# A graph network's node stage: the update's residual is added by TensorE, gamma is multiplied by VectorE, GpSimd keeps one addition

## The chip, the cores and the metric

The kernel runs on one core of a Trainium2 chip. The metric is the device time of one execution in microseconds. The kernel before took 1600.88 us, the median of three runs (1598.96 to 1605.73).

## The reference

Two layers of a graph network on 50,000 nodes of 128 features and 12,500 edges sorted by destination. The first is an attention layer over four edge types; the second passes messages along the edges, averages them at each node and updates the node. Each ends in a layer norm. All is fp32.

```python
x = _layernorm(x + _L0_gnn_ref(...))           # attention over 4 edge types
# second layer, for each node:
agg = segment_sum(msgs, dst) / clip(cnt, 1)    # zero where no edge ends
upd = relu(concat([x, agg]) @ uW1 + ub1) @ uW2 + ub2
upd = upd + x                                  # the update's residual
L1  = (upd - mean) * rsqrt(var + eps) * gamma + beta
x   = _layernorm(x + L1)
```

Most nodes have no edge that ends there. For them the attention layer is a product with W_self and a bias, and `agg` is zero, so both layers need only the node's own row.

## The kernel before, in words

The kernel has five stages, one after the other: constants (to about 43 us), the node stage (to about 730 us), scans over the edges' runs, the first layer on the edges, and the second layer on the edges (the edge stage here, from about 1300 us). The node stage computes both layers for all 50,000 rows as if they had no edge; the edge stages then overwrite the rows that have one. The change lies in the node stage. Beside the node work, that stage also gathers the rows of the edges' ends (four gathers for the sources, four for the destinations in each loop turn, L583), transposes them and forms their attention logits.

Rows are taken in groups of 4 x 128 (98 groups; two groups are loaded and stored together, 512 KB). The group's steps form a pipeline: every engine runs the same written-out order of steps, four (k = 0 to 3) in one loop turn, and in step k works on groups of different age. `at(turn, k, offset)` gives the group that is `offset` steps old. The engines meet only through semaphores; there is no planner. `need(eng, sem, value)` is a wait that is left out while its value is not positive.

TensorE's order in a step is: V (L613 and L615, the update's second product with w_u2 and its bias, into the one bank pV, for the group five steps old), U (L622, the first product, four steps old), S (L628 and L630, x times W_self plus x, into one of two banks pS), T (L639, transposes of x_in), X (L646, transposes of x1 into pX), then in two steps of four the transposes of gathered rows (L653), and in the fourth the logits (L660, L662). ScalarE's order is hid_t from pU with relu (L674), the square root of a batch of variances (L399), x_t from pT (L682), x1_t from pX (L687), x1 from pS scaled by the inverse deviation (L695), copies of the gathered rows (L702, L703) and the output rows (L445).

The rows x1 are the first layer norm's result, written by ScalarE. VectorE's `tail_add` (L410) adds pV and x1 into a buffer v; GpSimd's `tail_gamma` (L440) multiplies v by gamma into w, and its `tail_residual` (L435) forms xb = x1 + beta. One step later VectorE's `tail_scale` (L426, four instructions) forms w times the inverse deviation plus xb, which is the second layer norm and the outer residual. `stats` (L376) takes the statistics of the three layer norms of different groups: NORM1 from pS, NORM2 from v, NORM3 from w. The 12 x 6 numbers of a step are combined in one batch by L383, L384, L389 and L394; ScalarE takes the root (L399), VectorE the inverse (L405). VectorE puts these short instructions between the statistics, so that they need no wait: L410, L383, L384, one statistic, L389, one statistic, L394, two statistics of NORM2, three of NORM1, L405, L426, L416, the last of NORM1, four of NORM3.

GpSimd's order in a step is: indices for the gathers (L577, k = 2 and 3), `tail_residual`, four gathers (k = 2 and 3), `tail_gamma`. SyncE issues the loads of x_in and the stores of x1 and of the output.

The edge stage has a tail of its own on the same helpers, where TensorE already adds the residual (L1376, xd_t times the identity, after L1374 in each of four column blocks), VectorE multiplies the bank by gamma (L1458), and GpSimd only issues gathers and scatters.

Of the kernel before, what the change touches and what calls it, by code (L numbers as in the profile page):

```python
# [6 lines left out]
P = 128  # L7
QUAD = 4
# [32 lines left out]
def build(nc, x, src, dst, edge_attr, edge_type, W_rel, a_src_rel, a_dst_rel, b_rel, W_self, W_cross,  # L41
# [34 lines left out]
    with whole:  # L76
# [281 lines left out]

        ADD, SCALE, OUT = 5, 6, 7
        NORM1, NORM2, NORM3 = 0, 1, 2  # L360
        t_v, t_w, t_xb, t_y, t_nm, t_out = [sem("t_" + s) for s in ("sum", "gamma", "residual", "scaled", "shift", "out")]
        b_st = [sem(f"b_stats{i + 1}") for i in range(3)]
        b_half, b_spread, b_mv, b_sd, b_rs = [sem("b_" + s) for s in ("halves", "spread", "means", "deviation", "inverse")]
        BATCHES = GROUPS + SCALE

        def tail_buffers(tag, ctx):
            return {
                "v": sb(f"{tag}_v", [P, 2, QUAD, F], F32, ctx), "w": sb(f"{tag}_w", [P, 4, QUAD, F], F32, ctx),
                "xb": sb(f"{tag}_xb", [P, 2, QUAD, F], F32, ctx), "st": sb(f"{tag}_st", [P, 2, 3, QUAD, 6], F32, ctx),
                "mid": sb(f"{tag}_mid", [P, 3, QUAD, 2], F32, ctx), "mv": sb(f"{tag}_mv", [P, 2, 3, QUAD, 2], F32, ctx),  # L370
                "sd": sb(f"{tag}_sd", [P, 3, QUAD], F32, ctx), "rs": sb(f"{tag}_rs", [P, 2, 3, QUAD], F32, ctx),
                "nm": sb(f"{tag}_nm", [P, 2, QUAD], F32, ctx)}
# [31 lines left out]
            dve.wait_ge(b_sd, n + 1)  # L404
            dve.reciprocal(B["rs"][:, slot], B["sd"][:, :, :]).then_inc(b_rs, 1)  # L405

        def tail_add(dve, g, B, pV, c_V, count, x1_rows):
            need(dve, t_w, g.n - 1)
            dve.wait_ge(c_V, count)
            dve.tensor_tensor(B["v"][:, g.slot % 2], split(pV[:, :]), x1_rows, ALU.add).then_inc(t_v, 1)  # L410

        def tail_shift(dve, g, n, slot, B):

# [20 lines left out]
            need(pool, t_y, g.n - 1)  # L434
            pool.tensor_tensor(B["xb"][:, g.slot % 2], x1_rows, along(beta_b), ALU.add).then_inc(t_xb, 1)  # L435

        def tail_gamma(pool, g, B):
            need(pool, t_out, g.n - 3)
            pool.wait_ge(t_v, g.n + 1)
            pool.tensor_tensor(B["w"][:, g.slot], B["v"][:, g.slot % 2], along(gamma_b), ALU.mult).then_inc(t_w, 1)  # L440

        def tail_out(act, g, slot, B, out_rows):
            act.wait_ge(t_nm, g.n + 1)
            for j in range(QUAD):
# [18 lines left out]
        with ExitStack() as ctx:  # L463
            x_in = sb("x_in", [P, 2, 8 * F], F32, ctx)
            x_t = sb("x_t", [P, 2, GROUP], F32, ctx)
            x1 = sb("x1", [P, 2, 8, F], F32, ctx)
            x1_t = sb("x1_t", [P, 2, GROUP], F32, ctx)
            hid_t = sb("hid_t", [P, 2, GROUP], F32, ctx)
            o_out = sb("o_out", [P, 2, 8, F], F32, ctx)
            B = tail_buffers("n", ctx)  # L470
# [55 lines left out]
            with nc.Block() as block:  # L526
# [46 lines left out]
                @block.gpsimd  # L573
                def _(pool):
                    def indices(e, half):
                        need(pool, e_T, 2 * e + half - 1)
                        pool.tensor_copy(e_idx[:, 4 * half:4 * half + 4],  # L577
                                         (idx_src, idx_dst)[half][:, bass.ds(e * QUAD, QUAD)]).then_inc(e_ix, 1)
                        pool.wait_ge(e_ix, 2 * e + half + 1)

                    def gather(half):
                        for j in range(4 * half, 4 * half + 4):
                            pool.indirect_dma_start(e_rows[:, j, :], None, x[:, :],  # L583
                                                    bass.IndirectOffsetOnAxis(ap=e_idx[:, j:j + 1], axis=0)).then_inc(e_got[half], 16)

                    pool.memset(B["st"][:, :, :, :, :], 0.0).then_inc(c_zero, 1)

                    for half in range(2):
                        indices(0, half)
                        gather(half)  # L590

                    def step(turn, k):
                        ahead = has_edges(turn + 1) and k >= 2
                        if ahead:
                            indices(turn + 1, k - 2)
                        g = at(turn, k, ADD)
                        if g.real:
                            pool.wait_ge(c_x1, g.n + 1)
                            tail_residual(pool, g, B, rows_of(x1, g))
                        if ahead:  # L600
                            gather(k - 2)
                        if g.real:
                            tail_gamma(pool, g, B)
                    steps(pool, step)

                @block.tensor
                def _(pe):
                    def step(turn, k):
                        g = at(turn, k, ADD)
                        if g.real:  # L610
                            pe.wait_ge(c_hid, g.n + 1)
                            need(pe, t_v, g.n)
                            pe.matmul(pV[:, :], ones_b[:, :], along(u2b3), start=True, stop=False)  # L613
                            for j in range(QUAD):
                                ins = pe.matmul(pV[:, j * F:(j + 1) * F], hid_t[:, g.slot % 2, j * P:(j + 1) * P],  # L615
                                                w_u2[:, :], start=False, stop=(j == QUAD - 1))
                            ins.then_inc(c_V, 1)
                        g = at(turn, k, 4)
                        if g.real:
                            pe.wait_ge(c_x1t, g.n + 1)  # L620
                            need(pe, c_hid, g.n)
                            pe.matmul(pU[:, :], w_u1x[:, :], x1_t[:, g.slot % 2, :], start=True, stop=True).then_inc(c_U, 1)  # L622
                        g = at(turn, k, 1)
                        if g.real:
                            pe.wait_ge(c_xt, g.n + 1)
# [42 lines left out]
                def _(act):  # L668
                    def step(turn, k):
# [13 lines left out]
                        g = at(turn, k, 3)  # L683
                        if g.real:
                            act.wait_ge(c_X, g.n + 1)
                            need(act, c_U, g.n - 1)
                            act.copy(x1_t[:, g.slot % 2, :], pX[:, :]).then_inc(c_x1t, 1)  # L687
                        g, (n, slot, _) = at(turn, k, 2), batch(turn, k, 1)
                        if g.real:
                            act.wait_ge(b_rs, n + 1)  # L690
                            need(act, s_x1[g.slot // 2], 16 * g.turn)
                            need(act, t_xb, g.n - 3)
                            need(act, t_v, g.n - 3)
                            for j in range(QUAD):
                                ins = act.activation(rows_of(x1, g)[:, j, :], pS[g.slot % 2][:, j * F:(j + 1) * F], ACT.Copy,  # L695
                                                     scale=B["rs"][:, slot, NORM1, j:j + 1])
                            ins.then_inc(c_x1, 1)
# [13 lines left out]
                def _(dve):  # L711
                    dve.wait_ge(c_zero, 1)

                    def step(turn, k):
# [6 lines left out]
                        if real:  # L721
                            need(dve, b_half, 2 * (n - 1))
                        if a.real:
                            tail_add(dve, a, B, pV, c_V, a.n + 1, rows_of(x1, a))
                        if had:
                            for norm, offset in ((NORM1, 2), (NORM2, ADD + 1), (NORM3, SCALE + 1)):
                                g = at(turn, k, offset)
# [1 line left out]
                                    dve.wait_ge(b_st[norm], g.n + 1)  # L729
                            batch_halves(dve, before, old, B)  # L730
                        if a.real:
                            dve.wait_ge(t_v, a.n + 1)
                            stats(dve, B["v"][:, a.slot % 2], B["st"][:, slot, NORM2], (0,))
                        if had:
                            batch_spread(dve, before, old, B)
                        if a.real:
                            stats(dve, B["v"][:, a.slot % 2], B["st"][:, slot, NORM2], (1,))
                        if had:
                            batch_variance(dve, before, old, B)
                        if a.real:  # L740
                            stats(dve, B["v"][:, a.slot % 2], B["st"][:, slot, NORM2], (2, 3)).then_inc(b_st[NORM2], 1)
                        if b.real:
                            dve.wait_ge(c_S, b.n + 1)
                            stats(dve, split(pS[b.slot % 2][:, :]), B["st"][:, slot, NORM1], (0, 1, 2))
# [771 lines left out]
```

## Time and profile before

| what | value |
|---|---|
| unprofiled runs | 1600.88 us median (1598.96, 1600.88, 1605.73) |
| profiled execution | span 1603.6 us; its own time is not listed apart from the runs', one of which, 1605.73 us, lies 2.1 us above this span |
| busy share of the span | PE 71%, PEld 51%, DVE 86%, ACT 52%, POOL 62% |
| DMA | 147.24 MB, mean 92 GB/s |
| L583 gathers, POOL | 200 issues, 982 ns mean each |
| L440, POOL | 98 of 1273 ns mean |
| L435, POOL | 98 of 1268 ns mean |
| L389, DVE, node stage | 104 of 1351 ns mean, 12 elements a partition |

PE is TensorE's matmuls, PEld its weight loads, DVE VectorE, ACT ScalarE, POOL GpSimd, SP SyncE. A group row gives the line, engine and operation, the tiles out<-in (shapes, partitions x elements), the count, then busy time in us and the mean of one in ns, then the engine's idle time just before and what ended most of it. A row of one line or tile gives the shortest, median and longest in ns, and the first and last start in us. A timeline row gives the start and length in us, then what ran; instructions on one engine overlap a little, since each row holds its whole passage through the engine. A row of a stretch gives each engine's busy us and count, then TensorE's granted clock (1.00 is 2.4 GHz), the DMA share and GB/s. An fp32 matmul stands as two rows, a transpose as one.

### The profile page before, as it was taken

The numbers are of one execution on the slowest core, as the hardware profiler recorded it, in microseconds if no ns is written. First come the engines' busy times: TensorE is split into PE (matmuls) and PEld (weight loads), VectorE is DVE, ScalarE is ACT, GpSimd is POOL, SyncE is SP. The second block draws the span as 40 slices with busy tenths as digits, with TensorE's granted clock in tenths as the row PEclk, the third lists the DMA queues.
The fourth block names the chain that finished last, engine by engine and source line by source line (L and its number), as shares of the span: only waits on it lengthen the run. The fifth ranks groups of instructions, "written<-read, shape, count | busy, mean of one in ns | idle before, by whom it ended". The sixth has DMA issues, their size and how long they took to land. (4 is left out here: it accounts for less than half of the span.)

```text
span 1603.6 us, 25921 instructions
## 1 busy us (share of the span) xinstructions
PE 1131.2 (71%) x6280; PEld 825.1 (51%) x6280; DVE 1373.1 (86%) x3980; ACT 837.8 (52%) x1888; POOL 991.7 (62%) x1026
## 2 busy tenths in 40 slices
PE   0678787887888787861138778778778209999880
PEld 0566666666666565641125555556555105565550
DVE  3499999999999999998977999999999715877672
ACT  0567677777777776763104565555655202333331
POOL 1676767676767676740001677777777754777775
PEclk9988989998989998975559998999999658999996
DMA  3533434343434343422000111111111143444321
GB/s 59 164 114 134 141 132 142 132 142 131 144 131 144 127 147 119 153 68 67 2 13 21 36 41 50 46 38 54 41 47 41 33 114 106 124 128 131 115 64 35
DMA packets 80092, 147.24 MB, mean 92 GB/s; under 512 B 14342, under 2 KB 42923, under 8 KB 80038
## 3 DMA queue, kind: packets, MB, share of 16 engines
q1 hardware_dynamic: 63122, 114.70, 21.9%
q0 software_dynamic: 16304, 31.62, 7.0%
q8 instruction: 19, 0.31, 0.1%
q10 hardware_dynamic: 616, 0.35, 0.1%
q14 instruction: 31, 0.25, 0.1%
HBM read 77.05 MB, written 71.27 MB: 92 GB/s over the span
## 5 line engine op out<-in xcount | busy, mean ns | idle before, releaser
L583 POOL DMA_INDIRECT e_rows<-in_x_dram,e_idx x200 | 196.3, 982 | 54.9 <-issue 41.8
L622 PE MATMUL bank<-x_t,w_u1x 128*128 128x512 f32 x196 | 129.3, 746 | 104.2 <-ACT x_t L687 103.5
L435 POOL TENSOR_TENSOR n_xb<-x,beta_b 128x512 f32<-128x512 f32 x98 | 124.3, 1268 | 113.9 <-DVE n_w L426 78.4
L445 ACT ACTIVATE o_out<-n_w,n_nm,n_rs 128x128 f32<-128x128 f32 x392 | 164.9, 521 | 12.4 <-DVE n_nm L416 11.4
L1026 PE MATMUL bank<-w_rel,s_t 128*128 128x512 f32 x200 | 111.8, 665 | 56.6 <-DVE val L1093 48.7
L389 DVE SCALAR_TENSOR_TENSOR n_mid<-n_mid 128x12 f32<-128x12 f32 x104 | 140.5, 1351 | 0.2
L440 POOL TENSOR_TENSOR n_w<-n_v,gamma_b 128x512 f32<-128x512 f32 x98 | 124.7, 1273 | 25.2 <-DVE n_v L410 24.3
L630 PEld LDWEIGHTS bank<-w_self_id,x_t 128*128 128x128 f32 x784 | 123.3, 224 | 19.1 <-issue 14.6
L1210 POOL TENSOR_TENSOR ent<-ent 128x512 f32<-128x512 f32 x100 | 124.6, 1262 | 12.6 <-DVE ent L1102 10.6
L1227 POOL DMA_INDIRECT x_rows<-x_e,put_ix x100 | 113.9, 1139 | 29.1 <-issue 26.9
L630 PE MATMUL bank<-w_self_id,x_t 128*128 128x128 f32 x784 | 121.7, 307 | 0.0
L1342 POOL DMA_INDIRECT xs_r<-x_rows,get_ix x100 | 102.0, 1020 | 28.7 <-issue 26.6
L1347 POOL DMA_INDIRECT out_dram<-o_e,out_ix x100 | 100.8, 1008 | 29.5 <-issue 27.4
L399 ACT ACTIVATE n_sd<-n_mv,eps_col 128x12 f32<-128x12 f32 x104 | 32.6, 313 | 162.5 <-DVE n_mv L394 162.4
L426 DVE SCALAR_TENSOR_TENSOR n_w<-n_w,n_rs,n_xb 128x128 f32<-128x128 f32 x392 | 113.6, 352 | 4.1 <-issue 1.5
L1189 DVE TENSOR_TENSOR_SCAN rel_t<-same_g,tails,bank 128x512 f32<-128x512 f32 x96 | 114.9, 1257 | 0.9 <-PE bank L1033 0.9
L695 ACT ACTIVATE x<-bank,n_rs 128x128 f32<-128x128 f32 x392 | 113.6, 388 | 2.3 <-DVE n_rs L405 0.3
L376 DVE BATCH_NORM_STATS2 n_st<-bank 128x6 f32<-128x128 f32 x392 | 94.0, 279 | 19.1 <-PE bank L630 19.0
L999 POOL COPY d_t<-dst_t 128x512 f32 (+1 forms) x25 | 17.7, 710 | 148.7 <-POOLq L808 118.8
L615 PEld LDWEIGHTS bank<-w_u,hid_t 128*128 128x128 f32 x784 | 106.1, 196 | 3.0
L1078 ACT COPY ent<-bank 128x408 f32<-128x408 f32 x100 | 49.8, 498 | 110.1 <-PE bank L1054 108.0
L615 PE MATMUL bank<-w_u,hid_t 128*128 128x128 f32 x784 | 105.9, 279 | 0.0
(249 smaller groups left out, 3334.8 us busy)
## 6 DMA issues: line engine op xcount, KB each, us to landing
x_in<-in_x_dram SPq DMA_DIRECT2D x49, 512.0 KB, 4.0
x_rows<-x SPq DMA_DIRECT2D x48, 512.0 KB
out_dram<-o_out SPq DMA_DIRECT2D x48, 512.0 KB
same_g<-same_run SPq DMA_DIRECT2D x25, 256.0 KB, 3.6
reached_rows<-x_e SPq DMA_DIRECT2D x25, 256.0 KB, 2.4
more_h<-more_of_run SPq DMA_DIRECT2D x25, 256.0 KB
rcnt_h<-inverse_count SPq DMA_DIRECT2D x25, 256.0 KB
xl_r<-reached_rows SPq DMA_DIRECT2D x25, 256.0 KB
```

Of the source, the lines that this page charges most:

```text
L389: dve.scalar_tensor_tensor(mid[:, :, :, 1], mid[:, :, :, 0], F / 4.0, mid[:, :, :, 0], ALU.mult, ALU.mult).then_inc(b_spread, 1)
L426: ins = dve.scalar_tensor_tensor(w, w, B["rs"][:, slot, NORM2, j:j + 1], xb_rows[:, j, :], ALU.mult, ALU.add)
L435: pool.tensor_tensor(B["xb"][:, g.slot % 2], x1_rows, along(beta_b), ALU.add).then_inc(t_xb, 1)
L440: pool.tensor_tensor(B["w"][:, g.slot], B["v"][:, g.slot % 2], along(gamma_b), ALU.mult).then_inc(t_w, 1)
L445: ins = act.activation(out_rows[:, j, :], B["w"][:, g.slot, j, :], ACT.Identity, bias=B["nm"][:, g.slot % 2, j:j + 1], scale=B["rs"][:, sl ...
L583: pool.indirect_dma_start(e_rows[:, j, :], None, x[:, :], bass.IndirectOffsetOnAxis(ap=e_idx[:, j:j + 1], axis=0)).then_inc(e_got[half], 16)
L615: ins = pe.matmul(pV[:, j * F:(j + 1) * F], hid_t[:, g.slot % 2, j * P:(j + 1) * P], w_u2[:, :], start=False, stop=(j == QUAD - 1))
L622: pe.matmul(pU[:, :], w_u1x[:, :], x1_t[:, g.slot % 2, :], start=True, stop=True).then_inc(c_U, 1)
L630: ins = pe.matmul(to[:, j * F:(j + 1) * F], x_t[:, g.slot % 2, j * P:(j + 1) * P], w_self_id[:, :], start=False, stop=(j == QUAD - 1))
L1189: dve.tensor_tensor_scan(rel_t[:, r, :], same_g[:, g.slot, :], pM[r][:, :], start, ALU.mult, ALU.add).then_inc(f_scan, 1)
L1210: pool.tensor_tensor(dest, en[:, :, a, 0:F], en[:, :, b, 0:F], ALU.add).then_inc(done, 1)
L1227: pool.indirect_dma_start(x1_dram[:, :], bass.IndirectOffsetOnAxis(ap=put_ix[:, v.slot, j:j + 1], axis=0), x1_e[:, v.slot, j, :], None, bo ...
```

## The change

Five things change, all in the node stage. The product with w_u2 is followed in each column block by a product of x1_t (the transposed rows of x1, which ScalarE makes for U anyway) with the identity, so that pV holds update plus residual. VectorE multiplies pV by gamma straight into w, in the place where it added x1. The NORM2 statistics read pV and not v; the buffer v and its semaphore go. GpSimd's multiplication goes. x1_t gets four slots in place of two, since it is read one step later, and three waits name other semaphores; TensorE fills pV again only when both the multiplication and the NORM2 statistics of the group before are done.

```diff
-        def tail_add(dve, g, B, pV, c_V, count, x1_rows):
-            need(dve, t_w, g.n - 1)
+        def tail_gamma(dve, g, B, pV, c_V, count):
+            need(dve, t_out, g.n - 3)
             dve.wait_ge(c_V, count)
-            dve.tensor_tensor(B["v"][:, g.slot % 2], split(pV[:, :]), x1_rows, ALU.add).then_inc(t_v, 1)
+            dve.tensor_tensor(B["w"][:, g.slot], split(pV[:, :]), along(gamma_b), ALU.mult).then_inc(t_w, 1)
...
-        def tail_gamma(pool, g, B):
-            need(pool, t_out, g.n - 3)
-            pool.wait_ge(t_v, g.n + 1)
-            pool.tensor_tensor(B["w"][:, g.slot], B["v"][:, g.slot % 2], along(gamma_b), ALU.mult).then_inc(t_w, 1)
...
-            x1_t = sb("x1_t", [P, 2, GROUP], F32, ctx)
+            x1_t = sb("x1_t", [P, 4, GROUP], F32, ctx)
...
@@ GpSimd's step
-                        if g.real:
-                            tail_gamma(pool, g, B)
@@ TensorE's step
-                            need(pe, t_v, g.n)
+                            need(pe, t_w, g.n)
+                            need(pe, b_st[NORM2], g.n)
                             pe.matmul(pV[:, :], ones_b[:, :], along(u2b3), start=True, stop=False)
                             for j in range(QUAD):
-                                ins = pe.matmul(pV[:, j * F:(j + 1) * F], hid_t[:, g.slot % 2, j * P:(j + 1) * P],
-                                                w_u2[:, :], start=False, stop=(j == QUAD - 1))
+                                pe.matmul(pV[:, j * F:(j + 1) * F], hid_t[:, g.slot % 2, j * P:(j + 1) * P],
+                                          w_u2[:, :], start=False, stop=False)
+                                ins = pe.matmul(pV[:, j * F:(j + 1) * F], x1_t[:, g.slot, j * P:(j + 1) * P],
+                                                ident[:, :], start=False, stop=(j == QUAD - 1))
...
-                            pe.matmul(pU[:, :], w_u1x[:, :], x1_t[:, g.slot % 2, :], start=True, stop=True).then_inc(c_U, 1)
+                            pe.matmul(pU[:, :], w_u1x[:, :], x1_t[:, g.slot, :], start=True, stop=True).then_inc(c_U, 1)
@@ ScalarE's step
-                            need(act, c_U, g.n - 1)
-                            act.copy(x1_t[:, g.slot % 2, :], pX[:, :]).then_inc(c_x1t, 1)
+                            need(act, c_V, g.n - 3)
+                            act.copy(x1_t[:, g.slot, :], pX[:, :]).then_inc(c_x1t, 1)
...
-                            need(act, t_v, g.n - 3)
+                            need(act, c_X, g.n - 3)
@@ VectorE's step
-                            tail_add(dve, a, B, pV, c_V, a.n + 1, rows_of(x1, a))
+                            tail_gamma(dve, a, B, pV, c_V, a.n + 1)
...
-                            dve.wait_ge(t_v, a.n + 1)
-                            stats(dve, B["v"][:, a.slot % 2], B["st"][:, slot, NORM2], (0,))
+                            stats(dve, split(pV[:, :]), B["st"][:, slot, NORM2], (0,))
...
-                            stats(dve, B["v"][:, a.slot % 2], B["st"][:, slot, NORM2], (1,))
+                            stats(dve, split(pV[:, :]), B["st"][:, slot, NORM2], (1,))
...
-                            stats(dve, B["v"][:, a.slot % 2], B["st"][:, slot, NORM2], (2, 3)).then_inc(b_st[NORM2], 1)
+                            stats(dve, split(pV[:, :]), B["st"][:, slot, NORM2], (2, 3)).then_inc(b_st[NORM2], 1)
```

## Rows read from the trace of the kernel before

**Rows 1.** The page's first line.

```profile
span 1603.6 us, 25921 instructions
```

**Rows 2.** Busy time by stretch: the node stage, and part of the edge stage.

```profile
60.00:720.00 660.00, 534.27 (x3314) 419.60 (x3312) 645.89 (x2316) 482.55 (x1262) 442.03 (x434) 0.90 0.38 132
1350.00:1480.00 130.00, 124.71 (x615) 76.96 (x614) 99.74 (x307) 48.78 (x109) 96.87 (x114) 0.99 0.43 127
```

**Rows 3.** Single lines: L389 in both stages, then L410 (min/median/max ns).

```profile
L389 DVE SCALAR_TENSOR_TENSOR n_mid<-n_mid x104: 145/1124/4381, 43.8 to 726.4; 128x12 f32<-128x12 f32 x104
L389 DVE SCALAR_TENSOR_TENSOR e_mid<-e_mid x31: 171/172/242, 1304.7 to 1575.0; 128x12 f32<-128x12 f32 x31
...
L410 DVE TENSOR_TENSOR n_v<-bank,x x98: 666/673/692, 70.5 to 717.2; 128x512 f32<-128x512 f32 x98
```

**Rows 4.** Timeline of VectorE over two steps (start us, length us).

```profile
345.08 0.67 DVE L410 TENSOR_TENSOR n_v<-bank,x 128x512 f32<-128x512 f32 x1
...
346.83 0.67 DVE L376 BATCH_NORM_STATS2 n_st<-bank 128x6 f32<-128x128 f32 x3
...
349.96 0.67 DVE L410 TENSOR_TENSOR n_v<-bank,x 128x512 f32<-128x512 f32 x1
350.55 1.36 DVE L383 TENSOR_TENSOR n_mv<-n_st 128x24 f32<-128x24 f32 x1
...
352.43 1.07 DVE L394 TENSOR_TENSOR n_mv<-n_mv,n_mid 128x12 f32<-128x12 f32 x1
...
356.75 0.67 DVE L410 TENSOR_TENSOR n_v<-bank,x 128x512 f32<-128x512 f32 x1
```

**Rows 5.** Timeline of GpSimd beside the second of these steps.

```profile
350.57 1.28 POOL L440 TENSOR_TENSOR n_w<-n_v,gamma_b 128x512 f32<-128x512 f32 x1
...
352.20 1.26 POOL L435 TENSOR_TENSOR n_xb<-x,beta_b 128x512 f32<-128x512 f32 x1 [0.22 <-POOL e_idx L577]
```

**Rows 6.** Groups of VectorE by form, 60 to 720 us.

```profile
L389 DVE SCALAR_TENSOR_TENSOR n_mid<-n_mid 128x12 f32<-128x12 f32 x100 | 139.8, 1398 | 0.1
...
L376 DVE BATCH_NORM_STATS2 n_st<-n_v 128x6 f32<-128x128 f32 x392 | 100.6, 278 | 0.0
L376 DVE BATCH_NORM_STATS2 n_st<-bank 128x6 f32<-128x128 f32 x388 | 93.1, 279 | 12.5 <-PE bank L630 12.5
...
L383 DVE TENSOR_TENSOR n_mv<-n_st 128x24 f32<-128x24 f32 x100 | 43.0, 430 | 0.2
L394 DVE TENSOR_TENSOR n_mv<-n_mv,n_mid 128x12 f32<-128x12 f32 x100 | 33.7, 337 | 0.1
```

**Rows 7.** Waits, 60 to 720 us (total us, times, longest us).

```profile
PE bank L622 <- ACT x_t L687: 103.5, 43, 4.4
```

**Rows 8.** Busy time and granted clock after a long wait, and with none.

```profile
310.00:314.00 4.00, 4.00 (x15) 2.69 (x16) 4.00 (x16) 3.32 (x9) 2.02 (x2) 0.57 0.07 26
342.00:358.00 16.00, 15.24 (x106) 11.93 (x103) 15.81 (x67) 14.94 (x40) 11.55 (x13) 1.00 0.52 186
```

**Rows 9.** The edge stage: L1458's durations, and TensorE's timeline of one fill.

```profile
L1458 DVE TENSOR_TENSOR e_w<-bank,gamma_b x25: 690/691/692, 1343.2 to 1567.2; 128x512 f32<-128x512 f32 x25
...
1458.20 0.38 PE L1374 MATMUL bank<-w_u,up_t 128*128 128x128 f32 x2
...
1459.98 0.38 PE L1381 MATMUL bank<-beta,ones_b 128*128 128x512 bf16 x1
```

**Rows 10.** Timeline of TensorE: the first product of four steps in a row.

```profile
341.95 0.38 PE L613 MATMUL bank<-u2b,ones_b 128*128 128x512 bf16 x1
...
347.35 0.39 PE L613 MATMUL bank<-u2b,ones_b 128*128 128x512 bf16 x1 [0.41 <-ACT hid_t L674]
...
353.32 0.38 PE L613 MATMUL bank<-u2b,ones_b 128*128 128x512 bf16 x1
...
358.23 0.39 PE L613 MATMUL bank<-u2b,ones_b 128*128 128x512 bf16 x1
```

**Rows 11.** The loads of x_in: from issue to landing.

```profile
DMA to landing us min/median/max: 3.6/4.0/6.0
```

More of the change, by code:

```diff
@@ L360, in build @@
         NORM1, NORM2, NORM3 = 0, 1, 2
-        t_v, t_w, t_xb, t_y, t_nm, t_out = [sem("t_" + s) for s in ("sum", "gamma", "residual", "scaled", "shift", "out")]
+        t_w, t_xb, t_y, t_nm, t_out = [sem("t_" + s) for s in ("gamma", "residual", "scaled", "shift", "out")]
         b_st = [sem(f"b_stats{i + 1}") for i in range(3)]
@@ L367, in tail_buffers @@
             return {
-                "v": sb(f"{tag}_v", [P, 2, QUAD, F], F32, ctx), "w": sb(f"{tag}_w", [P, 4, QUAD, F], F32, ctx),
+                "w": sb(f"{tag}_w", [P, 4, QUAD, F], F32, ctx),
                 "xb": sb(f"{tag}_xb", [P, 2, QUAD, F], F32, ctx), "st": sb(f"{tag}_st", [P, 2, 3, QUAD, 6], F32, ctx),
```

## The prediction

> **What bounds the kernel now.** I read first the page's totals, to see which engines are nearly full, then the busy time by stretch, to separate the node stage from the rest, then VectorE's groups and single instructions inside the node stage, and last the waits of the other engines. The totals say only that VectorE leads, with 86% of the span of 1603.6 us [rows 1]. The stretch 60 to 720 us [rows 2], almost all of the node stage, is where the change lies: VectorE is busy 645.9 of 660 us, TensorE 534.3, ScalarE 482.6, GpSimd 442.0. The update's addition L410 runs 98 times from 70.5 to 717.2 us [rows 3], so a step of this stage lasts 646.7 / 97 = 6.667 us (26.7 us for the four steps of one loop turn). VectorE is full, and sets that step.
>
> But it is not full of work. L389 is an instruction of 12 elements. In the edge stage, where GpSimd issues only gathers and scatters, it takes 171 to 242 ns; in the node stage its median is 1124 and its longest 4381 ns [rows 3]. Its neighbours L383 and L394 have long forms too, and what makes them long is seen beside GpSimd's rows: L383 at 350.55 lasts 1.36 us and ends with the multiplication L440 (350.57, 1.28 us), and L394 at 352.43 lasts 1.07 us and ends with the addition L435 (352.20, 1.26 us) [rows 4, 5]. L389's longest is as long as three or four of these in a row. Group totals less 100 short forms (L389's shortest is 0.145 us; I take 0.15, and 0.18 for the wider L383) give the sum over 60 to 720 us: L389 139.8 - 15 = 125 us, L383 43.0 - 18 = 25 us, L394 33.7 - 15 = 19 us [rows 3, 6], together 169 us. These three instructions read two operands, both from SBUF; L376, with one input, runs 0.28 us through the same time. The Trainium skill ("SBUF — State Buffer", section "Who interferes with whom") has it as a rule: a VectorE instruction with two SBUF inputs and a GpSimd instruction that reads SBUF exclude one another for a whole instruction. By that rule the trace agrees, with 1.28 us of GpSimd beside 1.36 us of VectorE.
>
> One turn shows it step by step [rows 4]: L410 to L410 is 4.88 us (345.08 to 349.96) with no block, and 6.79 us in the next step with two (L383 1.36, L394 1.07). L394 feeds ScalarE's square root L399, and behind that in ScalarE's order stands L687, for which TensorE's L622 waited 103.5 us in 43 waits of up to 4.4 us [rows 7]. After such a wait TensorE is granted 0.57 of full speed, so part of it at 1.2 GHz (310 to 314 us), where it had 1.00 (2.4 GHz) in the stretch 342 to 358 us with no long wait [rows 8].
>
> **The change part by part.**
>
> *GpSimd loses L440.* 98 multiplications of 1.28 us go [rows 5], 125 us of GpSimd. L440 waits for L410, and L383, L384 and L389 follow L410 on VectorE: it is released exactly to collide. Of the long instructions that I matched against GpSimd's rows nearly all had L440 in them; those beside L435 alone were the 20-odd long L394, such as 352.43 beside L435 at 352.20 [rows 4, 5], about the 19 us of that group [rows 6]. So 169 - 19 = 150 us of blocking goes.
>
> *L435 stays.* It waits for L426 of VectorE and then runs 1.27 us; VectorE has after L426 only L416, five statistics with one input (0.28 us each) and the new multiplication from PSUM, none blocked, before the next L383. So on time it collides with nothing. It is late once a turn, behind the eight gathers, whose issue takes 0.98 us each on the page. I count one or two blocks of up to 1.27 us a turn, 0.3 to 0.6 us a step, between nothing and a block in each step.
>
> *VectorE's own work.* L410 (PSUM plus rows) becomes a multiplication of PSUM by gamma: the same instruction stands in the edge stage, L1458 at 691 ns against 673 [rows 3, 9], +0.02 us. The twelve statistics stay; four read PSUM instead of SBUF, and the groups have 279 and 278 ns [rows 6]: nothing. The wait for t_v goes, nothing measurable. VectorE's step without blocks is 4.9 us, with them 5.2 to 5.5. The Trainium skill ("Perfetto Trace Analysis", section "Identifying Performance Opportunities") gives a VectorE access about 60 ns on SBUF and 125 ns on PSUM, which would cost the four moved statistics 0.26 us a step; the measured means don't show it, and by either VectorE's step stays under TensorE's below.
>
> *TensorE gains four fp32 products with the identity a group.* The edge stage has this very pattern: L1374 and L1376 alternate over the four column blocks from 1458.20 to L1381 at 1459.98 [rows 9], 1.78 us for both kinds, so 0.89 us for the added kind. At full clock, TensorE's step from L613 to L613 is 5.40 us with a wait of 0.41 (341.95 to 347.35), 5.97 with the logits (to 353.32) and 4.91 with a wait of 0.32 (to 358.23) [rows 8, 10]. Without waits: 4.99 + 5.97 + 4.59, and a fourth (also with an edge transpose) taken as 4.99, in all 20.5 us a turn. With 4 x 0.89 it is 24.1 us, 6.03 a step. **This is the new bound**: above VectorE's 5.5 and above ScalarE, whose 482.6 us over 99 steps are 4.9 a step [rows 2].
>
> *Clock.* The long waits go with the blocks, and a TensorE that is busy nearly throughout held 0.99 from 1350 to 1480 us, with its edge-stage mix of the same fp32 products [rows 2]. I take full clock. The Trainium skill ("TensorE: Matmul & The Clock Gate", Part 1) says likewise that activity, not frequency scaling, releases the half rate.
>
> *The bank pV is held longer.* Before, TensorE could refill it after L410 (0.67 us); now only after the last NORM2 statistic. From 345.08 to 346.83, where the next statistics start, that is 1.75 us [rows 4]; a fill takes the 1.78 us of rows 9 and some 0.25 for L613's product, in all 2.03 [rows 9], and TensorE comes back to L613 about 6 us after it started there, so 4.0 us after the fill, some 2 us more than the 1.75 that VectorE needs. A block of 1.27 still fits. Hidden. What waits behind L613 if it doesn't fit is the whole of TensorE's step, S for VectorE's NORM1 statistics above all.
>
> *x1_t has four slots*, its copy L687 waits for a V three groups back: never late. The waits for c_X and c_V instead of t_v and c_U name work a step or more old: nothing.
>
> *Loads.* x_in lands in a median of 4.0, at most 6.0 us [rows 11]. The product to come stands ahead of the transposes that need it and gives the load 0.9 us more in the step; the stage's traffic rises from 132 GB/s [rows 2] by a tenth. Nothing, at worst 2 us a turn.
>
> **The sum.** 6.03 a step, plus 0.05 for small waits where the order of four engines doesn't fit: 6.08. 97 x (6.667 - 6.08) = 57 us. The profiled execution's span is 1603.6 us, so the new one 1547; the unprofiled runs have a median of 1600.9, 2.7 lower (one of the three, 1605.7, stands 2.1 above the span, as an execution would with what lies around it). I forecast 1545 us. What lies before 70.5 and after 717.2 us [rows 3] I take as unchanged; no transfer is moved to another queue or past another, and SyncE's order stays.
>
> **Rivals.**
>
> *B: TensorE's waits and its clock come only half back.* For it: 534.3 us busy over 99 steps is 5.40 us a step at the mean clock of 0.90 [rows 2]; adding 0.89 / 0.90 = 0.99 gives 6.39, with the small waits 6.45, so 97 x 0.22 = 21 us, 1580. Against it: the low clock follows the long waits.
>
> *C: slower, the single bank pV.* VectorE's multiplication and statistics and TensorE's fill of the same bank can't overlap. If TensorE comes to L613 only when VectorE has ended its step (held at L622 for L687, which stands behind the square root and so behind L394), each step costs VectorE's 4.9 and the fill's 2.03 and some 0.2 of signals, 7.15 us: +0.48 x 97 = 47, so 1648. It decides from the point where VectorE idles before its multiplication for about 2.2 us in each step. For it: TensorE's order is fixed, and L622 did wait for L687. Against it: L394 stands among the statistics of the first 1.75 us of VectorE's step, only two short ScalarE instructions lie between it and L687, and TensorE spends 2.03 us in V before it wants L687's result.
>
> *D: L435 collides in more steps.* With a block in each step VectorE has 4.9 + 1.2 = 6.1, level with TensorE, and the two jostle for some 6.3 to 6.45: 1565 to 1580, I say 1572. For it: 19 us of blocks beside L435 stand in the trace already [rows 6]. Against it: its release by L426. The rule of the Trainium skill named above ("SBUF — State Buffer") speaks for a part of it too, since L435 still reads SBUF.
>
> *E: the change doesn't free VectorE*, because the gathers' descriptor work on GpSimd and not its arithmetic makes L389 long. Then VectorE stays at 6.6 and nothing is won: 1600. Against it: the edge stage issues gathers and scatters from GpSimd with 96.9 of 130 us busy [rows 2] and has no L389 over 242 ns.
>
> **How the numbers follow.** Forecast A 0.62, B 0.16, D 0.10, E 0.05, C 0.07. A's own range is 1522 (no waits at all, and some 5.8 a step if the fourth step is a plain 4.3) to 1560. The range reaches over B and D: 1524 to 1586. Within 0.5% of before is no change that a measurement of this kernel tells. Faster: A, B, D, 0.88; same: E, 0.05; slower: C, 0.07.
>
> **What would show it.** L389 near 0.15 us in the median and VectorE's busy time in the stage down by some 150 us, with idle time before the multiplication that ends on TensorE; L622's wait for L687 nearly gone; the granted clock near 1.0 in the stage; the multiplication's period 6.0 to 6.1 us. Wrong: a period over 6.4 with TensorE idle before L613 for the NORM2 statistics (C), L389 or L383 still over 1 us beside L435 in most steps (D), beside gathers alone (E), or a clock that stays at 0.90 (B).

## The result, and the profile after

The changed kernel takes 1505.76 us, the median of four runs (1502.77 to 1507.42), against 1602.04 us; the ratio is 0.9399, 95% interval 0.9379 to 0.9418. That is 96 us less, where 57 were forecast, and below the range of 1524 to 1586. The sign was right, and so was the part on VectorE's blocks in kind; TensorE's own step was taken too long.

The page after: span and busy times, then the slices of TensorE, VectorE and TensorE's granted clock.

```profile
span 1503.3 us, 27295 instructions
...
PE 1142.5 (76%) x7064; PEld 877.3 (58%) x7064; DVE 1257.9 (84%) x3980; ACT 837.8 (56%) x1888; POOL 872.5 (58%) x928
...
PE   0699999999999999401588787878786059999790
...
DVE  3399999999999999899689999999998427777672
...
PEclk9999999999999999755599999998999559999995
```

The profiled span fell by 100.3 us, 2.8 of it ahead of the node stage. The node stage's multiplication, still called L410, since the lines moved only behind it, answers to the addition of [rows 3]:

```profile
L410 DVE TENSOR_TENSOR n_w<-bank,gamma_b x98: 670/678/694, 68.9 to 618.4; 128x512 f32<-128x512 f32 x98
...
L383 DVE TENSOR_TENSOR n_mv<-n_st x104: 167/176/1657, 40.7 to 626.4; 128x24 f32<-128x24 f32 x104
...
L389 DVE SCALAR_TENSOR_TENSOR n_mid<-n_mid x104: 143/151/1216, 41.0 to 626.7; 128x12 f32<-128x12 f32 x104
...
L394 DVE TENSOR_TENSOR n_mv<-n_mv,n_mid x104: 146/153/1954, 41.2 to 626.9; 128x12 f32<-128x12 f32 x104
```

A step is (618.4 - 68.9) / 97 = 5.665 us, against 6.667: 97 x 1.002 = 97 us, nearly the whole difference. L389's median fell from 1124 to 151 ns. Busy time of this stretch, to be read against [rows 2] (busy us of PE, PEld, DVE, ACT, POOL, then granted clock, DMA share, GB/s):

```profile
60.00:620.00 560.00, 541.54 (x4090) 471.02 (x4090) 529.14 (x2307) 480.59 (x1257) 319.94 (x334) 1.00 0.45 155
```

TensorE is now the fullest, 96.7%, at full clock (2.4 GHz) where the stage had 0.90. VectorE's 529.1 of 560 us still holds blocks. Between its first and last L410 it is busy 524.3 of 549.5 us, 5.41 a step, where it was 638.5 of 646.7, 6.58 a step; so it stays nearly as full as TensorE. Its timeline in two steps, and GpSimd's beside it:

```profile
308.28 1.17 DVE L394 TENSOR_TENSOR n_mv<-n_mv,n_mid 128x12 f32<-128x12 f32 x1
...
313.45 0.69 DVE L410 TENSOR_TENSOR n_w<-bank,gamma_b 128x512 f32<-128x512 f32 x1 [0.65 <-PE bank L611]
314.06 1.64 DVE L383 TENSOR_TENSOR n_mv<-n_st 128x24 f32<-128x24 f32 x1
```

```profile
308.15 1.28 POOL L435 TENSOR_TENSOR n_xb<-x,beta_b 128x512 f32<-128x512 f32 x1 [0.22 <-POOL e_idx L572]
...
313.39 0.95 POOL L578 DMA_INDIRECT e_rows<-in_x_dram,e_idx  x1 [0.30 <-issue]
314.37 1.28 POOL L435 TENSOR_TENSOR n_xb<-x,beta_b 128x512 f32<-128x512 f32 x1
```

Twice a turn the remaining addition comes late, behind gathers, and blocks L394 or L383: both end with it. L383 has begun 0.31 us before the addition's recorded start; why it is held from there on is not shown. Group totals less short forms (60 to 620 us) are 30 us for L383 and 22 for L394, with 6 for the logits' L763, 0.6 us a step. The waits (total, times, longest) show what a block does to TensorE, whose first product of a step waits for the NORM2 statistics:

```profile
DVE n_w L410 <- PE bank L611: 20.8, 26, 2.4
PE bank L607 <- DVE n_st L376: 16.2, 23, 1.8
```

### The profile page after: what moved, and what is told of

The parts are those of the page before. It is cut to its first block and busy times, and to the rows that moved or that the text cites. A ratio compares the mean times of both kernels' runs of the same rounds, so it can differ in the third digit from the quotient of the medians.

```text
span 1503.3 us, 27295 instructions
## 1 busy us (share of the span) xinstructions
PE 1142.5 (76%) x7064; PEld 877.3 (58%) x7064; DVE 1257.9 (84%) x3980; ACT 837.8 (56%) x1888; POOL 872.5 (58%) x928
## 5 line engine op out<-in xcount | busy, mean ns | idle before, releaser
L376 DVE BATCH_NORM_STATS2 n_st<-bank 128x6 f32<-128x128 f32 x784 | 189.9, 284 | 19.4 <-PE bank L626 19.2
L440 ACT ACTIVATE o_out<-n_w,n_nm,n_rs 128x128 f32<-128x128 f32 x392 | 165.1, 524 | 8.3 <-DVE n_nm L416 7.5
L1021 PE MATMUL bank<-w_rel,s_t 128*128 128x512 f32 x200 | 116.3, 688 | 58.9 <-DVE val L1088 51.2
L611 PE MATMUL bank<-ident,x_t 128*128 128x128 f32 x784 | 151.6, 275 | 0.0
L609 PE MATMUL bank<-w_u,hid_t 128*128 128x128 f32 x784 | 151.2, 274 | 0.0
L609 PEld LDWEIGHTS bank<-w_u,hid_t 128*128 128x128 f32 x784 | 126.3, 191 | 2.9
L626 PEld LDWEIGHTS bank<-w_self_id,x_t 128*128 128x128 f32 x784 | 104.7, 194 | 34.2 <-issue 31.5
L611 PEld LDWEIGHTS bank<-ident,x_t 128*128 128x128 f32 x784 | 119.0, 192 | 0.0
L426 DVE SCALAR_TENSOR_TENSOR n_w<-n_w,n_rs,n_xb 128x128 f32<-128x128 f32 x392 | 111.6, 347 | 2.6
L626 PE MATMUL bank<-w_self_id,x_t 128*128 128x128 f32 x784 | 105.0, 278 | 0.0
L1049 PE MATMUL bank<-w_cross,act_t 128*128 128x136 f32 x600 | 98.8, 304 | 6.6 <-ACT act_t L1080 4.5
L618 PE MATMUL bank<-x_t,w_u1x 128*128 128x512 f32 x196 | 100.4, 594 | 0.0
```

The lines of the kernel that those rows point to most:

```text
L376: ins = dve.bn_stats(st[:, j, :], rows_in[:, j, :])
L440: ins = act.activation(out_rows[:, j, :], B["w"][:, g.slot, j, :], ACT.Identity, bias=B["nm"][:, g.slot % 2, j:j + 1], scale=B["rs"][:, sl ...
L611: ins = pe.matmul(pV[:, j * F:(j + 1) * F], x1_t[:, g.slot, j * P:(j + 1) * P], ident[:, :], start=False, stop=(j == QUAD - 1))
L626: ins = pe.matmul(to[:, j * F:(j + 1) * F], x_t[:, g.slot % 2, j * P:(j + 1) * P], w_self_id[:, :], start=False, stop=(j == QUAD - 1))
L1021: pe.matmul(pXW[j % 2][:, :], s_t[:, g.slot, j * P:(j + 1) * P], w_rel[:, :], start=True, stop=True).then_inc(f_XW, 1)
```

## The experiments

Each ran beside the kernel before on the same chip, whose median was 1601.8 to 1602.7 us each time. Without the identity products, with the addition cut, with the products doubled or put into the kernel before, and without gamma, a kernel doesn't compute the full result; the other six do. "Step" is the distance of the 98 instructions on VectorE (L410, L418 in one kernel), from its first and last start in each trace.

| kernel | median us | ratio to before, 95% interval | step us |
|---|---|---|---|
| changed | 1505.8 | 0.9379 to 0.9418 | 5.665 |
| no identity products | 1493.2 | 0.9296 to 0.9333 | 5.556 |
| addition cut | 1484.0 | 0.9240 to 0.9280 | 5.459 |
| both | 1452.4 | 0.9043 to 0.9085 | 5.094 |
| before, with identity products | 1604.4 | 1.0004 to 1.0033 | 6.670 |
| changed, addition ahead of indices | 1508.2 | 0.9391 to 0.9430 | 5.703 |
| changed, identity products twice | 1569.4 | 0.9770 to 0.9806 | 6.341 |
| before, no gamma | 1490.1 | 0.9271 to 0.9312 | 5.532 |
| before, gamma on VectorE | 1540.7 | 0.9593 to 0.9628 | 6.048 |
| changed, gathers spread | 1484.8 | 0.9258 to 0.9284 | 5.464 |
| the same, bias folded | 1473.8 | 0.9196 to 0.9222 | 5.343 |
| changed, addition in pieces | 1505.6 | 0.9379 to 0.9411 | 5.658 |
| before, gathers spread | 1540.1 | 0.9599 to 0.9628 | 6.044 |

**No identity products.**

```diff
-                                pe.matmul(pV[...], hid_t[...], w_u2[:, :], start=False, stop=False)
-                                ins = pe.matmul(pV[...], x1_t[...], ident[:, :], start=False, stop=(j == QUAD - 1))
+                                ins = pe.matmul(pV[...], hid_t[...], w_u2[:, :], start=False, stop=(j == QUAD - 1))
```

> The changed kernel without the four products of x1_t with the identity (its output lacks the update's residual). Theory 1: the changed kernel is bound by TensorE at some 5.5 us a step (23 us a turn), and my 6.03 was too high because the steps of before that I took it from held waits on ScalarE at the weight loads. Then without the products TensorE needs 4.6, VectorE's 4.9 plus 0.3 of blocks binds: 5.2 a step, 1505.8 - 98 x 0.5 = 1457 us. Rival 2: VectorE and its blocks bind the changed kernel already (5.7 a step), TensorE only waits for it: then under 15 us less, 1490 or more.

13 us less, so theory 1's 49 are refuted, and rival 2's number (under 15) is the one that came. VectorE is busy 530.8 of the 538.9 us from its first to its last L410: beneath TensorE's bound lies VectorE's own, 5.56 with its blocks, closer than I had it. Rival 2's reason, that VectorE alone binds the changed kernel, doesn't hold: it gave the doubled products below under 1540, and they took 1569.

**Addition cut.**

```diff
-            pool.tensor_tensor(B["xb"][:, g.slot % 2], x1_rows, along(beta_b), ALU.add).then_inc(t_xb, 1)
+            pool.tensor_tensor(B["xb"][:, g.slot % 2, 0:1, 0:1], x1_rows[:, 0:1, 0:1], along(beta_b)[:, 0:1, 0:1], ALU.add).then_inc(t_xb, 1)
```

What the addition no longer fills is cleared once, ahead of the stage.

> The changed kernel with GpSimd's addition x1 + beta cut to one element a row (the outer residual and beta are left out of the output), so that GpSimd hardly blocks VectorE. Theory 1: TensorE binds at its own 5.49 a step, the 0.23 above it are waits after blocks: -22 us, 1483. Rival 2 (VectorE with its blocks binds): 4.9 to 5.5 a step whatever TensorE needs, down to TensorE's floor; the two agree here unless the gain is under 5 us, which would say that the blocks cost nothing at all.

1484.0 against 1483. TensorE is busy for 399.2 of 400 us at a clock of 1.00 and the step is 5.459: this is TensorE's own step. No long form of L383, L389 or L394 is left (longest 235, 172, 172 ns), with as many gathers as before, so GpSimd's arithmetic makes the blocks and not its gathers (rival E). The Trainium skill ("SBUF — State Buffer", section "Who interferes with whom") has a VectorE instruction with two SBUF inputs contend with a GpSimd instruction that reads SBUF; this run agrees, since L383's longest falls from 1657 to 235 ns when the addition goes.

**Both.**

> Both of the last two together (no identity products, addition cut to one element). Theory 1: VectorE without blocks binds at 4.9 a step, -80 us, 1426, with its busy time near the whole stage. Rival 2: the same. Rival 3 (ScalarE's order or the loads bind from about 5.3 on): 1455 or more.

1452.4, 26 above theory 1 and just under rival 3's 1455: at 5.094 the loads and ScalarE begin to count. ScalarE is busy 376.9 of 400 us and waits 22.5 more for TensorE's transposes of x_in, and VectorE waits 17.1 for ScalarE's root. Which of the two binds is left open. TensorE's wait for the loads, from 100 to 500 us:

```profile
PE bank L634 <- DMA x_in<-in_x_dram: 29.6, 38, 1.8
```

**Before, with identity products.** x1_t has four slots, and V the products of the changed kernel.

> The kernel before with the four identity products added in TensorE's V (the residual is then added twice), all else as it was, GpSimd's multiplication included. Theory 1: VectorE and its blocks bind at 6.6 a step, TensorE with 5.5 has room: 1602 to 1612. Rival (TensorE's order is on the path through its waits for ScalarE): up to 0.89 x 98 = 87 more, 1690.

1604.4: 0.89 us of TensorE work a step cost some 3 us in all (0.6 to 5 by the interval) while VectorE was the bound. TensorE's granted clock is 0.95 from 100 to 500 us, where it was 0.90.

**Identity products twice.** The second matmul of the pair is issued twice.

> The changed kernel with the four identity products done twice (the residual is added twice). If TensorE's own work is one of two nearly equal bounds, its step goes from 5.46 to 6.35 and becomes the only one, with VectorE's blocks hidden: (6.35 - 5.67) x 98 = 67 us more, 1573. If VectorE alone bound the changed kernel there would be room for part of it: under 1540. If the longer hold of the bank pV were the bound, the fill's 0.89 would come on top in full: 1593.

1569.4, against 1573, and against 1593 if the longer hold of pV were the bound; the step is 6.341 against a forecast of 6.35. TensorE is busy 400.0 of 400 us, and VectorE has no block left. From 5.459 to 6.341 is 0.88 for the four products, the 0.89 of [rows 9].

**Before, no gamma.** `tail_add` writes w, the NORM2 statistics read w, `tail_gamma` isn't called, and the waits are set to match.

> The kernel before with GpSimd's multiplication by gamma left out (VectorE writes update plus residual straight into w; gamma is missing from the output), TensorE and VectorE's addition as before. This is the removal alone. Theory 1: VectorE then needs 4.97 plus 0.6 of blocks by L435, 5.57 a step, TensorE 4.6: 1602 - 98 x 1.1 = 1495 us, near the 1493 of the changed kernel without identity products. Rival (the gain comes from the short hold of x1 and v or from elsewhere in the change): 1540 or more.

1490.1. Taking the multiplication from GpSimd is worth 112 us by itself. Against this kernel, which leaves gamma out, the whole change takes 16 more: that is what it pays for gamma on VectorE and the four products on TensorE.

**Before, gamma on VectorE.** GpSimd's call of `tail_gamma` goes, and:

```diff
                             stats(dve, B["v"][:, a.slot % 2], B["st"][:, slot, NORM2], (2, 3)).then_inc(b_st[NORM2], 1)
+                            need(dve, t_out, a.n - 3)
+                            dve.tensor_tensor(B["w"][:, a.slot], B["v"][:, a.slot % 2], along(gamma_b), ALU.mult).then_inc(t_w, 1)
```

> The kernel before with the multiplication by gamma moved from GpSimd to VectorE (v times gamma, after the NORM2 statistics), TensorE as before: the change without TensorE's part, and a complete result. VectorE has 0.6 us more a step: 4.97 + 0.6 + 0.6 of blocks = 6.2, 1556 us; if the multiplication, which reads two SBUF operands, is itself blocked or moves L435 out of the way the step lies between 5.6 and 6.6: 1500 to 1600.

1540.7, a step of 6.05, with VectorE busy 398.3 of 400 us. So TensorE's part of the change earns 35 us over this simpler one, by sparing VectorE one pass of 0.67 us.

**Addition ahead of indices.**

```diff
-                        if ahead:
-                            indices(turn + 1, k - 2)
                         g = at(turn, k, ADD)
                         if g.real:
                             pool.wait_ge(c_x1, g.n + 1)
                             tail_residual(pool, g, B, rows_of(x1, g))
                         if ahead:
+                            indices(turn + 1, k - 2)
+                            pool.tensor_tensor(e_seen[...], e_idx[...], e_idx[...], ALU.add)
                             gather(k - 2)
```

> The changed kernel with GpSimd's addition (L435) put ahead of the index copies in k = 2 and 3, so that it no longer waits behind them for TensorE's transposes of gathered rows; a one-element addition of the indices stands before the gathers. Theory 1 (TensorE's own 5.46 us and VectorE's 4.97 plus 0.6 of blocks share the bound of 5.67): the block in k = 3 goes, VectorE drops to 5.2, the step to 5.5 to 5.6: 1490 to 1500 us, the result complete. Rival (the blocks are made by the gathers ahead of L435 in k = 0, which stay): 1502 to 1508, no change.

No gain: the rival's number came. L394's blocks went and L383's grew, and L384 is blocked too (100 to 500 us, busy us and mean ns):

```profile
L383 DVE TENSOR_TENSOR n_mv<-n_st 128x24 f32<-128x24 f32 x70 | 55.1, 787 | 0.0
...
L384 DVE TENSOR_TENSOR n_mid<-n_st 128x12 f32<-128x12 f32 x70 | 24.6, 351 | 0.0
```

**Gathers spread.**

```diff
-                        ahead = has_edges(turn + 1) and k >= 2
-                        if ahead:
-                            indices(turn + 1, k - 2)
+                        ahead = has_edges(turn + 1) if k >= 2 else (has_edges(turn) and not (isinstance(turn, int) and turn == 0))
+                        if ahead and k == 2:
+                            indices(turn + 1, 0)
+                        if ahead and k == 0:
+                            indices(turn, 1)
...
-                            gather(k - 2)
+                            gather((0 if k >= 2 else 1), ((0, 1), (2, 3))[k % 2])
```

> The changed kernel with two gathers in each of GpSimd's four steps in place of four in two of them (half 1 is gathered in k = 0 and 1 of the turn that uses it); the result is complete. Theory 1 (TensorE's 5.46 and VectorE's 4.97 plus 0.6 of blocks share the bound; the blocks come from an addition that is late behind four gathers): the additions come on time, the blocks go, TensorE alone binds at 5.46 to 5.5, as in the run with the addition cut: 1484 to 1490 us. Rival (the blocks only move to other steps, as when the additions were put ahead of the index copies): 1500 or more.

1484.8, as forecast. Busy times from 100 to 500 us, of this kernel, and the same groups as above:

```profile
100.00:500.00 400.00, 400.00 (x3066) 354.04 (x3064) 364.75 (x1735) 356.04 (x952) 241.32 (x256) 1.00 0.48 166
...
L383 DVE TENSOR_TENSOR n_mv<-n_st 128x24 f32<-128x24 f32 x73 | 12.8, 175 | 0.0
L394 DVE TENSOR_TENSOR n_mv<-n_mv,n_mid 128x12 f32<-128x12 f32 x73 | 11.2, 154 | 0.0
L389 DVE SCALAR_TENSOR_TENSOR n_mid<-n_mid 128x12 f32<-128x12 f32 x73 | 11.1, 152 | 0.0
```

Beside the 399.2 us of the run with the addition cut, this is the same kernel time, within the runs' noise, with the addition in place: an addition that comes on time costs nothing that shows.

**Gathers spread, bias folded.** The run above, and:

```diff
-                            pe.matmul(pV[:, :], ones_b[:, :], along(u2b3), start=True, stop=False)
...
-                            act.copy(x1_t[:, g.slot, :], pX[:, :]).then_inc(c_x1t, 1)
+                            act.activation(x1_t[:, g.slot, :], pX[:, :], ACT.Identity, bias=u2c[:, 0:1]).then_inc(c_x1t, 1)
```

The constants form u2c and U's corrected bias, and each first product into pV now starts its column block.

> The run with spread gathers, and also the update's bias taken out of TensorE's V: the product of 512 columns in bf16 goes (0.22 us a step), the centred bias is added to x1_t in ScalarE's copy, and U's bias is corrected for it once in the constants; the result is complete. If TensorE alone binds then: 0.22 x 98 = 21 us less than with spread gathers, 1463 to 1468. If the loads of x_in or VectorE bind from about 5.3 us a step: 5 to 15 us less only.

1473.8, the best complete kernel here, 11 us below the last. The step fell by 0.12 and not 0.22: TensorE is busy 396.6 of 400 us, and VectorE's inverse L405 (here L413) now waits for ScalarE's root, 12.9 us in 37 waits. Second answer, then: something else begins to bind near 5.3, and what it is isn't settled.

**Addition in pieces.** Four `tensor_tensor` of one row block each in place of one.

> The changed kernel with GpSimd's addition cut into four instructions of 128 columns, back to back. If a waiting VectorE instruction gets its turn between two GpSimd instructions, a block is at most a fourth as long and VectorE falls to some 5.1 a step: 1485 to 1492. If it waits until GpSimd has nothing more ready, as L389 of the kernel before did for 4.38 us beside three instructions in a row, nothing is won and the four cost more than the one: 1505 to 1515.

1505.6, no change. The time is the second answer's, its reason only half: L383's longest fell from 1657 to 434 ns and L389's to 411, so these were let in between the pieces, but L394 went up to 1336 ns, beside all four. VectorE's busy time fell from 384.4 to 373.0 us in 400, and the step didn't follow. When a waiting instruction is let in is left open.

**Before, gathers spread.** The edit of the spread run in the kernel before.

> The kernel before with the same spread gathers, GpSimd's multiplication and all else as it was. The multiplication is still released by L410 just ahead of L383 and L389, so about one block of 1.1 us a step remains: 4.97 + 1.1 = 6.1; what goes is the pile of three in a row once a turn: 1550 us. If spreading lets more multiplications come on time into the path of L383 and L389 the gain is smaller: 1570 to 1600.

1540.1, 10 below the forecast, but the blocks didn't stay with L383 and L389: L426 took them. Its median is 340 ns, its mean over 100 to 500 us 652:

```profile
L426 DVE SCALAR_TENSOR_TENSOR n_w<-n_w,n_rs,n_xb 128x128 f32<-128x128 f32 x264 | 156.8, 652 | 1.8
```

So 62 us of the kernel before hung on gathers in bursts, which piled three GpSimd instructions on one another; part of them belongs to the addition, whose blocks cost the changed kernel 21 (1505.8 to 1484.8). With gathers spread in both kernels the change is worth 55 us (1540.1 to 1484.8) and not 96.

## Why the prediction was wrong

**The step that failed** is "without waits: 4.99 + 5.97 + 4.59, and a fourth taken as 4.99, in all 20.5 us a turn", and with it "6.03 a step. This is the new bound". The term is mis-sized: TensorE's own step is 5.46 where it is never kept waiting. And it isn't the one bound of the changed kernel: VectorE with its blocks has 5.41 us of busy time a step there and took 5.56 without the products, so the two are level and hold each other up, at 5.665. The product of a step that starts V, in the kernel with spread gathers:

```profile
303.34 0.38 PE L609 MATMUL bank<-u2b,ones_b 128*128 128x512 bf16 x1
...
308.18 0.38 PE L609 MATMUL bank<-u2b,ones_b 128*128 128x512 bf16 x1
...
313.46 0.38 PE L609 MATMUL bank<-u2b,ones_b 128*128 128x512 bf16 x1
...
318.73 0.38 PE L609 MATMUL bank<-u2b,ones_b 128*128 128x512 bf16 x1
...
325.28 0.38 PE L609 MATMUL bank<-u2b,ones_b 128*128 128x512 bf16 x1
```

A turn is 325.28 - 303.34 = 21.94 us; less 4 x 0.89 it is 18.4 for the old work, not 20.5. Step by step the old work is 3.95, 4.39, 4.38 and 5.66, where the sum had 4.59, 4.99, 4.99 and 5.97. The 2.1 us a turn too much, 0.54 a step, are gaps: 1.55 us in the three steps of [rows 10], which no matmul row calls a wait, and 0.6 in the fourth, which was set equal to the first. One of them, in the kernel before (start, length; PEld is the weight load):

```profile
348.28 1.21 ACT L695 ACTIVATE x<-bank,n_rs 128x128 f32<-128x128 f32 x4
...
348.50 1.13 PE L622 MATMUL bank<-x_t,w_u1x 128*128 128x512 f32 x2
...
349.61 0.10 PEld L628 LDWEIGHTS bank<-lang3c,ones_b 128*128 128x128 bf16 x1 [0.81 <-issue]
349.64 0.38 PE L628 MATMUL bank<-lang3c,ones_b 128*128 128x512 bf16 x1
...
355.97 0.10 PEld L628 LDWEIGHTS bank<-lang3c,ones_b 128*128 128x128 bf16 x1 [0.77 <-ACT x L695]
```

and the same place in the changed kernel:

```profile
306.70 1.02 PE L618 MATMUL bank<-x_t,w_u1x 128*128 128x512 f32 x2
...
307.14 0.10 PEld L624 LDWEIGHTS bank<-lang3c,ones_b 128*128 128x128 bf16 x1 [0.24 <-issue]
307.57 0.38 PE L624 MATMUL bank<-lang3c,ones_b 128*128 128x512 bf16 x1
```

From U to S took 1.14 us and takes 0.87. L628's weights were loaded only after ScalarE's L695 had ended (349.49); the profile names no releaser there, but it names L695 in the next step (355.97). Since U's matmul row reaches to 349.63, the matmul row shows no idle time; the wait stands in the weight loads' rows. This place makes 0.78 of the 1.55 us. The rest lies ahead of L622 and L613, 0.31 of it at the two waits that I did take off: a matmul row lasts longer than the distance to the next one, so the 0.41 us shown before 347.35 stood for 0.57 (from 346.34, where the last transposes began, it is 1.01 us, and 0.44 with no wait). The weight load's row shows it:

```profile
347.35 0.10 PEld L613 LDWEIGHTS bank<-u2b,ones_b 128*128 128x128 bf16 x1 [0.65 <-ACT hid_t L674]
```

In the kernel before, the waits of these weight loads (60 to 700 us) were

```profile
PEld bank L628 <- issue: 36.1, 54, 1.4
PEld bank L628 <- ACT x L695: 32.5, 42, 0.9
PEld bank L613 <- ACT hid_t L674: 21.1, 42, 3.6
```

I took only the matmuls' waits into the sum. A step taken from a time when TensorE follows another engine is not TensorE's step. That the gaps are such waits is read from the rows; that they go once VectorE is free is shown by the runs with TensorE busy 399 to 400 of 400 us.

**Point by point.**

- *VectorE is bound and blocked, 150 of 169 us of blocks go.* Right in kind: L440's removal alone gave 112 us. But 114 us of VectorE's busy time went (638.5 to 524.3) and not 150. The blocks left are larger than the one estimate and at the upper end of the other: 0.6 us a step of 0.3 to 0.6; VectorE's step is 5.56 where TensorE has no products with the identity.
- *VectorE's own work unchanged.* Right: 678 against 673 ns for L410, and the statistics from PSUM have 284 ns on the page after, against 278 and 279 in [rows 6]. The Trainium skill ("Perfetto Trace Analysis", section "Optimizing Scalar/DVE Operations") has some 60 ns against 125 for an access, an estimate of 0.26 us a step more; the trace doesn't agree, with four times 6 ns, 0.02.
- *Four products at 0.89 us.* Right: 0.88 by the doubling, and nearly free in the kernel before (3 us).
- *Full clock.* Right: 1.00 against 0.90, and TensorE no longer waits for L687. Rival B is out.
- *The bank's longer hold is hidden.* Nearly: TensorE waited 16 us for the NORM2 statistics in the stage, behind blocks. Rival C, which made this 2.2 us in each step, is out; what I saw against it held.
- *0.05 us of small waits.* 5.665 - 5.46 = 0.20, four times as much; the run with the addition cut shows that they come from the blocks.
- *Loads.* Hidden, as forecast, in the changed kernel and with gathers spread (5.67 and 5.46). Where TensorE has no products ahead of its transposes of x_in it did wait for them (100 to 500 us): 15.8 us at a step of 5.56, 29.6 at 5.09, and 33.9 in the kernel before with gathers spread.
- *Rival D* (a block in more steps) came nearer to what happened than its chance of 0.10 says. Blocks stood in about two steps of four and not in each, but with TensorE at 5.46 VectorE was level with it all the same, and the two jostle. That is the 0.20 over TensorE's own step, where D had 0.27 to 0.42. *Rival E* is out.

So the sum had 6.08 where 5.46 + 0.20 was measured: 0.57 too much for TensorE's own step and 0.15 too little for the waits. The difference, 0.415 x 97 = 40 us, is the 39 by which the forecast missed.

## What to carry to other kernels

Here a GpSimd pass over SBUF beside a full VectorE cost what it blocked: 98 multiplications of 1.27 us cost 112 us. Look for tiny VectorE instructions with two SBUF inputs and a long maximum, and then for what makes the GpSimd pass late; here, two gathers a step in place of four in two steps gave 21 us more. And before an engine's step is taken as its floor, read its waits in the weight loads' rows too, and take the floor from a stretch where nothing ahead of that engine is slower.

## What the hardware showed beyond that

A blocked VectorE instruction can sit through several GpSimd instructions in a row. One of L389's longest in the kernel before, and GpSimd beside it:

```profile
249.75 4.38 DVE L389 SCALAR_TENSOR_TENSOR n_mid<-n_mid 128x12 f32<-128x12 f32 x1
...
249.41 0.96 POOL L583 DMA_INDIRECT e_rows<-in_x_dram,e_idx  x1 [0.30 <-issue]
250.39 1.27 POOL L440 TENSOR_TENSOR n_w<-n_v,gamma_b 128x512 f32<-128x512 f32 x1
251.61 1.26 POOL L435 TENSOR_TENSOR n_xb<-x,beta_b 128x512 f32<-128x512 f32 x1
252.83 1.25 POOL L440 TENSOR_TENSOR n_w<-n_v,gamma_b 128x512 f32<-128x512 f32 x1
```

It ends with the third of them, and 22 blocks of this kind make up 96 of the 140 us that L389 takes in the stage. It also begins 0.64 us before the first, while GpSimd has only a gather running. Gathers alone held none of these instructions (235 ns at most with the addition cut), so what holds it in that time is open.

Blocks are not bound to an instruction: with other timing they moved from L389 to L383, L384, L394 or L426, so that removing a place of collision without removing the lateness gained nothing (1508.2).
